# A state-space block whose first half batch has a head of its own, with the row statistics moved from that head into the loop

## The diff under test

The first half batch gets a head written out by hand. Its products no longer go through the two banks of `side` but through the banks of `ps_y`, `ps_a` and `ps_c`, which are unused until the loop. VectorE normalises two of the four row tiles, does the convolution of three of the four channel groups (TensorE that of the first), takes the Relu part of delta, the bf16 parts of the B and C rows, and the softplus sum and delta*u of the first pair; GpSimd does the softplus sum of the second pair in step 1 of the loop. The Exp and Ln of the softplus are done for one pair at a time. TensorE runs 24 bf16 matmuls on a zeroed tile first, with an output that nothing reads. The weights have semaphores by group. The gate products and two C rows of the first half batch move into steps 0 and 1 of the loop, and the diagonal weights of channel groups 1 to 3 are no longer waited for in the head.

The row statistics of half batches 2 to 15 leave the head: the 15 loads into free buffers, the 60 BatchNormStats and 60 aggregates go. In their place, in steps 10 to 16 of each half batch but the last two, ScalarE sums the rows of the tile two half batches ahead (4 Copy and 4 Square passes with `accum_out`, and a few small operations), and VectorE does four small operations in step 20. Half batch 1 has its statistics in the head, by VectorE.

```diff
...
+    BY_DVE = (1, 2, 3)
+    PROJECTED = BY_DVE + (0,)
+    WARM = 24
...
+    FIRST_LATE = {0: (("c", 1), ("c", 2), ("gate", 0), ("gate", 1)), 1: (("gate", 2), ("gate", 3))}
...
+        by_bank = [ps_a[:, 0], ps_a[:, 1], ps_a[:, 2], ps_c[:, :]]
+        wide_y = ps_y[:, :, :].rearrange("p (a b) d -> p a (b d)", a=2)
+        first_delta_bank = [wide_y[:, 0], wide_y[:, 1], ps_c[:, :], ps_a[:, 2]]
...
-            for G in range(1, NH):
-                eng.dma_start(room[G - 1], x_rows[G]).then_inc(x_seen, 16)
...
-            softplus(0, 0)
-            times_x(0, 0)
-            softplus(0, 1)
-            eng.wait_ge(stats_ready, 2)
...
+                if H == 0 and s == 1:
+                    softplus(0, 1)
...
+            def row_statistics(G, s):
+
+                of = slice(TB * G, TB * G + TB)
+                if s in (10, 11):
+                    eng.wait_ge(x_loaded, 16 * G + 16)
+                    for t in (2 * (s - 10), 2 * (s - 10) + 1):
+                        after(eng, row_ops, 2 * TB * (G - 2) + t - 1)
+                        eng.activation(unread[:, t % 2], xt[:, t], ACT.Copy, accum_out=sums[:, t:t + 1]).then_inc(row_ops, 1)
+                elif s == 12:
+                    eng.wait_ge(row_ops, 2 * TB * (G - 2) + TB)
+                    eng.activation(minus_mean[:, :], sums[:, :], ACT.Copy, scale=-1.0 / D).then_inc(ln_steps, 1)
+                    eng.activation(mv[:, of, 0], sums[:, :], ACT.Copy, scale=1.0 / D)
+                elif s in (13, 14):
+                    eng.wait_ge(ln_steps, 5 * G + 1)
+                    for t in (2 * (s - 13), 2 * (s - 13) + 1):
+                        after(eng, row_ops, 2 * TB * (G - 2) + TB + t - 1)
+                        eng.activation(unread[:, t % 2], xt[:, t], ACT.Square, bias=minus_mean[:, t:t + 1],
+                                       accum_out=squares[:, t:t + 1]).then_inc(row_ops, 1)
+                elif s == 15:
+                    eng.wait_ge(row_ops, 2 * TB * (G - 1))
+                    eng.activation(mv[:, of, 1], squares[:, :], ACT.Copy, scale=1.0 / D).then_inc(ln_steps, 1)
+                elif s == 16:
+                    norm_scale(G)
...
+            eng.preload_act_table_set("silu_and_others")
+            for n, k in enumerate(PROJECTED):
+                eng.wait_ge(first_project, n + 1)
+                eng.activation(xin[:, k, PAD:PAD + CH], by_bank[n], ACT.Copy).then_inc(first_xin, 1)
+            eng.wait_ge(first_xin, KI)
+            eng.activation(tail[:, :, :], xin[:, :, CH:CH + PAD], ACT.Copy).then_inc(tail_saved, 1)
+            for n, k in enumerate(BY_DVE):
+                eng.wait_ge(conv_dve, n + 1)
+                eng.activation(xc[:, 0, k], xc[:, 0, k], ACT.Silu).then_inc(first_xc, 1)
+            eng.wait_ge(first_conv, 1)
+            eng.wait_ge(taps_in, 32)
+            eng.activation(xc[:, 0, 0], wide_y[:, 0], ACT.Silu, bias=tab[:, 0, 0:1]).then_inc(xc_ready, 1)
+            eng.preload_act_table_set("natural_log_exp_and_others")
+            wait_filled(eng, 0, "xdbl", 0)
+            eng.activation(xd[3 * BC:XD, :], side[3 * BC:XD, bank_of(0, "xdbl", 0)], ACT.Copy).then_inc(dt_ready, 1)
+            norm_scale(1)
+            for k in (0, 1):
+                first_abs_of(k)
+            eng.wait_ge(first_abs, 2)
+            eng.activation(soft[:, 0:2], soft[:, 0:2], ACT.Exp, scale=-1.0).then_inc(first_exp, 1)
+            eng.wait_ge(first_exp, 1)
+            eng.activation(soft[:, 0:2], soft[:, 0:2], ACT.Ln, bias=one[:, 0:1]).then_inc(first_soft, 1)
...
+                if m == 0:
+                    times_d(0)
+                    norm_rows(1)
+                for name, k in FIRST_LATE.get(m, ()):
+                    read_out(0, name, k)
+                if H + 2 < NH:
+                    row_statistics(H + 2, s)
...
+            eng.wait_ge(warm_set, 1)
+            for n in range(WARM):
+                eng.matmul(ps_a[:, 2], parts[:, 0, 0:P], parts[:, 0], start=True, stop=True)
+            eng.wait_ge(rows_ready, 1)
+            eng.wait_ge(first_rows, 1)
+            for k in range(KD):
+                for t in range(TB):
+                    mm = eng.transpose(wide_y[:, k, t * P:t * P + P], xt[:, t, k * P:k * P + P], ident[:, :])
+                mm.then_inc(first_turn, 1)
+            eng.wait_ge(proj_in, 16)
+            eng.wait_ge(first_u, 1)
+            eng.wait_ge(first_u_dve, 1)
+            for n, k in enumerate(PROJECTED):
+                for kb in range(KD):
+                    mm = eng.matmul(by_bank[n], w_in[:, kb, k * P:k * P + P], u_cols[:, kb], start=kb == 0, stop=kb == KD - 1)
+                mm.then_inc(first_project, 1)
...
+            for tap in range(KC):
+                mm = eng.matmul(wide_y[:, 0], diag_conv[:, 0, tap], xin[:, 0, tap:tap + CH], start=tap == 0, stop=tap == KC - 1)
+            mm.then_inc(first_conv, 1)
...
+            for k in range(KI):
+                eng.matmul(first_delta_bank[k], w_dt[3 * BC:XD, k * P:k * P + P], xd[3 * BC:XD, :],
+                           start=True, stop=True).then_inc(first_delta, 1)
...
-            for G in range(1, NH):
-                eng.wait_ge(x_seen, 16 * (NH - 1))
-                last = norm(G, room[G - 1])
-            last.then_inc(ln_steps, 1)
-            norm_sums(1, OTHER_ROWS)
-            norm_shift(1, OTHER_ROWS)
...
+            for n, k in enumerate(BY_DVE):
+                now = xc[:, 0, k]
+                eng.wait_ge(first_xin, n + 1)
+                eng.tensor_scalar(now, xin[:, k, 0:CH], taps[:, k, 0:1], tab[:, 0, k:k + 1], ALU.mult, ALU.add).then_inc(conv_steps, 1)
+                for tap in range(1, KC):
+                    eng.wait_ge(conv_steps, (KC - 1) * n + tap)
+                    eng.scalar_tensor_tensor(now, xin[:, k, tap:tap + CH], taps[:, k, tap:tap + 1], now,
+                                             ALU.mult, ALU.add).then_inc(conv_steps if tap < KC - 1 else conv_dve, 1)
...
+            eng.tensor_tensor(delta[:, 0, 0:2], delta[:, 0, 0:2], soft[:, 0:2], ALU.add).then_inc(delta_ready, 1)
+            eng.wait_ge(delta_ready, 1)
+            eng.wait_ge(xc_ready, 1)
+            eng.tensor_tensor(du[:, 0, 0:2], delta[:, 0, 0:2], xc[:, 0, 0:2], ALU.mult).then_inc(du_ready, 1)
...
+                if s == 20 and 2 <= H + 2 < NH:
+                    norm_shift(H + 2)
...
```

More of the change, by code:

```diff
@@ L1315, in state_space_block @@
         shift = sb("shift", [P, NH * TB])
+        sums = sb("sums", [P, TB])
+        squares = sb("squares", [P, TB])
+        minus_mean = sb("minus_mean", [P, TB])
+        unread = sb("unread", [P, 2, D], BF16)
         u_cols = sb("u_cols", [P, KD, CH])
@@ L1340, in state_space_block @@
         side = ps("side", [P, 2, CH])
-        room = [hc[:, r].rearrange("p a (t d) -> p (a t) d", d=D) for r in range(RING)]
-        room += [tile[:, 1, 2 * i:2 * i + 2].rearrange("p a (t d) -> p (a t) d", d=D) for tile in (delta, du, xc) for i in range(2)]
-        room += [yg[:, :, :], yo[:, :, :], xr[:, :, :]]
+        by_bank = [ps_a[:, 0], ps_a[:, 1], ps_a[:, 2], ps_c[:, :]]
+        wide_y = ps_y[:, :, :].rearrange("p (a b) d -> p a (b d)", a=2)
+        first_delta_bank = [wide_y[:, 0], wide_y[:, 1], ps_c[:, :], ps_a[:, 2]]
         weights_in, consts, ident0 = sem("weights_in"), sem("consts"), sem("ident0")
         setup, a_exp = sem("setup"), sem("a_exp")
-        x_loaded, x_seen = sem("x_loaded"), sem("x_seen")
+        x_loaded, row_ops = sem("x_loaded"), sem("row_ops")
+        first_rows, first_turn, first_u, first_u_dve = sem("first_rows"), sem("first_turn"), sem("first_u"), sem("first_u_dve")
+        first_project, first_xin, first_conv, conv_steps, conv_dve = (sem("first_project"), sem("first_xin"), sem("first_conv"),
+                                                                     sem("conv_steps"), sem("conv_dve"))
+        first_xc, first_delta, first_abs, first_relu = sem("first_xc"), sem("first_delta"), sem("first_abs"), sem("first_relu")
+        first_exp, first_soft, warm_set = sem("first_exp"), sem("first_soft"), sem("warm_set")
+        taps_in, proj_in, out_in = sem("taps_in"), sem("proj_in"), sem("out_in")
         ln_steps, inv_ready, stats_ready, rows_ready = sem("ln_steps"), sem("inv_ready"), sem("stats_ready"), sem("rows_ready")
@@ L1360, in state_space_block @@
         xr_loaded, y_stored = sem("xr_loaded"), sem("y_stored")
-        NW = 7
-        SETUP = 3 + KI + 2
+        NW = 3
+        SETUP, DIAGS = 4, 5
         def after(eng, sem, count):
@@ L1570, in soft_exps @@
             def soft_exps(G):
+                if G == 0:
+                    eng.wait_ge(first_abs, KI)
+                    eng.activation(soft[:, 2:4], soft[:, 2:4], ACT.Exp, scale=-1.0).then_inc(soft_exp, 1)
+                    return
                 wait_taken(eng, G, "delta", 2)
@@ L1576, in soft_logs, with norm_scale @@
                 eng.wait_ge(soft_exp, G + 1)
```

(124 more changed lines are left out.)

52 lines of the change are left out of this document (16 added, 36 removed).

## The program it belongs to

```python
x = x + _L0_attn_b_ref(_layernorm(x, axis=-1), ...)

def _layernorm(x, axis=-1, eps=1e-05):
    m = jnp.mean(x, axis=axis, keepdims=True)
    v = jnp.var(x, axis=axis, keepdims=True)
    return (x - m) / jnp.sqrt(v + eps)

def _L0_attn_b_ref(x, W_in, conv_w, conv_b, W_x, W_dt, b_dt, A_log, D, W_out):
    ...
    x_and_res = x @ W_in
    x_in, res = jnp.split(x_and_res, 2, axis=-1)
    x_conv = silu(_causal_dw_conv(x_in, conv_w, conv_b))        # 4 taps
    x_dbl = x_conv @ W_x
    dt, Bm, Cm = jnp.split(x_dbl, [DT_RANK, DT_RANK + N_STATE], axis=-1)
    delta = jax.nn.softplus(dt @ W_dt + b_dt)
    A = -jnp.exp(A_log)
    y = _selective_scan(x_conv, delta, A, Bm, Cm, D)   # h = exp(delta*A)*h + delta*B*u ; y = sum(h*C) + u*D
    return y * silu(res) @ W_out
```

## Baseline

| what | value |
|---|---|
| time before, median of 3 runs | 4085.45 us (4085.1 to 4089.49) |
| the profiled execution, own time | 4085.27 us |
| its span | 4083.5 us |
| TensorE, matmul (PE) | 3507.6 us busy, 86% |
| VectorE (DVE) | 2677.4 us busy, 66% |
| GpSimd (POOL) | 2294.7 us busy, 56% |
| ScalarE (ACT) | 1964.8 us busy, 48% |
| delta*u*B by GpSimd, L1459 | 512 operations, 1197.9 us busy, mean 2370 ns |
| exp(delta*A) by ScalarE, L1604 | 1024 operations, 687.6 us busy, mean 690 ns |
| scans by VectorE, L1878 | 1024 operations, 622.6 + 606.9 us busy |

### Profiler output for the unedited kernel

The page is one execution under the profiler, slowest core; times in us unless marked ns, Lnnn a source line. Parts: engine busy times, 40 slices in busy tenths (PEclk is TensorE's granted clock), DMA queues, the critical chain, the costliest instruction groups (busy, mean ns, idle before and its releaser), DMA issues. The chain is left out here.

```text
span 4083.5 us, 43481 instructions
## 1 busy us (share of the span) xinstructions
PE 3507.6 (86%) x14538; PEld 2188.6 (54%) x14538; DVE 2677.4 (66%) x4056; ACT 1964.8 (48%) x3036; POOL 2294.7 (56%) x1270
## 2 busy tenths in 40 slices
PE   6999999962999977888888888888888867299998
PEld 3555555531666643555555555555555555156665
DVE  5555555367721116888999999898889996764111
ACT  3333333250321116777777777777777765122111
POOL 1111111001655415999999999999999991055543
PEclk8999999985999988889999999999899978699999
DMA  1000010061334340000000000000000005134443
GB/s 66 31 31 31 31 36 31 21 214 16 97 105 129 101 141 11 6 16 16 2 15 16 16 16 16 16 16 16 16 11 6 11 11 164 61 76 109 115 114 69
DMA packets 194655, 206.56 MB, mean 51 GB/s; under 512 B 34848, under 2 KB 181152, under 8 KB 194480
## 3 DMA queue, kind: packets, MB, share of 16 engines
q1 hardware_dynamic: 165808, 169.73, 13.1%
q0 software_dynamic: 28672, 34.63, 4.8%
HBM read 152.93 MB, written 51.38 MB: 50 GB/s over the span
## 5 line engine op out<-in xcount | busy, mean ns | idle before, releaser
L1459 POOL TENSOR_TENSOR b_hc<-b_du,b_b_all 128x1024 f32<-128x1024 f32 x512 | 1197.9, 2370 | 56.9 <-PE b_ps_y L1772 41.6
L1604 ACT ACTIVATE b_ps_a<-b_delta,b_a_log 128x512 f32<-128x512 f32 x1024 | 687.6, 690 | 254.7 <-DVE b_hc L1878 251.2
L1878 DVE TENSOR_TENSOR_SCAN b_hc<-b_ps_a,b_carry,b_hc 128x512 f32<-128x512 f32 x512 | 622.6, 1264 | 52.9 <-ACT b_ps_a L1604 48.0
L1878 DVE TENSOR_TENSOR_SCAN b_hc<-b_ps_a,b_hc 128x512 f32<-128x512 f32 x512 | 606.9, 1213 | 64.9 <-ACT b_ps_a L1604 56.7
L1772 PEld LDWEIGHTS b_ps_y<-b_ident,b_hc 128*128 128x128 f32 x4096 | 517.7, 150 | 174.0 <-issue 71.3
L1772 PE MATMUL b_ps_y<-b_ident,b_hc 128*128 128x128 f32 x4096 | 577.8, 288 | 23.6 <-POOL b_hc L1469 23.5
L1893 DVE TENSOR_TENSOR b_hc<-b_hc,b_ps_c 128x1024 f32<-128x1024 f32 x352 | 421.9, 1199 | 44.5 <-PE b_ps_c L1779 43.7
L231 POOL TENSOR_TENSOR a_sq<-a_hs 128x1024 f32<-128x1024 f32 x16 | 30.9, 1932 | 673.0 <-DVE a_hs L506 673.0
L1469 POOL TENSOR_TENSOR b_hc<-b_hc,b_c_some 128x1024 f32<-128x1024 f32 x160 | 378.9, 2368 | 41.0 <-DVE b_carry L1884 36.2
L370 PE MATMUL a_ring<-a_h,a_w_mlp 128*128 128x512 f32 x768 | 344.4, 596 | 5.7 <-DVE a_h L477 5.7
L846 ACT ACTIVATE f_hid<-f_ring,f_b 128x512 f32<-128x512 f32 x128 | 87.9, 687 | 349.5 <-PE f_ring L937 349.5
(11 more groups left out here) (396 smaller groups left out, 5767.7 us busy)
## 6 DMA issues: line engine op xcount, KB each, us to landing
f_w<-in_f_w SPq DMA_DIRECT2D x32, 1024.0 KB, 7.5
g_w<-in_f_w SPq DMA_DIRECT2D x32, 1024.0 KB, 7.6
a_xt<-in_x SPq DMA_DIRECT2D x16, 512.0 KB, 3.3
a_xr<-in_x SPq DMA_DIRECT2D x16, 512.0 KB, 4.4
x<-a_yt SPq DMA_DIRECT2D x16, 512.0 KB, 3.2
f_xt<-x SPq DMA_DIRECT2D x16, 512.0 KB, 4.7
rows_tab<-f_xn SPq DMA_DIRECT2D x16, 512.0 KB, 3.1
b_xt<-x SPq DMA_DIRECT2D x16, 512.0 KB, 3.8
```

What stands on the lines that cost most here:

```text
L1459: eng.tensor_tensor(hc[:, u % RING], du[:, Hu % 2, 2 * i:2 * i + 2], b_all[:, n].unsqueeze(1).broadcast_to([P, 2, CH]), ALU.mult).then_inc ...
L1604: eng.activation(ps_a[:, q % BANKS], delta[:, H % 2, 2 * i + j], ACT.Exp, scale=a_log[:, 2 * i + j, n:n + 1]).then_inc(a_ready, 1)
L1878: eng.tensor_tensor_scan(h, ps_a[:, (2 * m + j) % BANKS], h, first, ALU.mult, ALU.add).then_inc(scanned, 1)
```

## Measured

The edit cost 1.3% of the run time.

| | before | after |
|---|---|---|
| time, median of 4 runs | 4085.27 us (4085.01 to 4089.49) | 4140.08 us (4139.03 to 4141.48) |
| ratio to before, 95% interval | | 1.0132 (1.012 to 1.0143) |
| span of the profiled execution | 4083.5 us | 4139.7 us |
| first delta*u*B on GpSimd (block begins at 1499.1 / 1500.3) | 1586.66 us | 1538.34 us |
| first gated product on VectorE (step 19 of the first half batch) | 1648.06 us | 1610.71 us |

The account below looks back on a forecast made before the run. POOL and the ring behind it were taken to set the loop's length, so an earlier first POOL step comes off the time. 4085.5 - 52 + 2 + 11 to 13 gives about 4047 us, 8 in 10 between 4029 and 4068.

Parts of the forecast that it names:

- The head: Serial chain ahead of the loop: POOL's first step comes about 52 us sooner (13.5, 18, 17.5 and some 3 us).
- between the start of the Silu and the end of delta*u: In the head: 27.7 us become about 10, with one pair waited for and reads shared; 17.5 us saved.
- The four projections: In the head: 1.88 us each, 7.5 us if the clock is up; with convolution and reads about 13, saving 18 us.
- the wait for the statistics of all rows: In the head, before POOL's first step: this wait and the gap since du ended go, 13.5 us saved.
- What the first steps give back: In the loop: POOL's second softplus sum now lies there and gives back about 2 us.
- ScalarE's passes: Loop steps 10 to 14, 14 half batches: 72 us of ACT work, a fifth of it charged.
- its strongest way to a slower kernel: In the loop: ACT's passes delay exponentials and scans one for one, 72 us added against 50 saved, about 4107 us; slower 0.05.
- VectorE's four small operations: In the loop: "some" time, without its own price, within about 13 us that also holds a fifth of ACT's passes.

## Review

### Why the prediction was wrong

The prediction said 4047 us (4029 to 4068), faster, and the changed kernel took 4140.08 us against 4085.27.

**The main cause.** Four operations of VectorE on 128x4 in step 20 of 14 half batches, which refine the inverse deviation and form the shift, lengthen the second half of each, from step 19 to step 3, to 68.2 to 69.0 us, where the kernel before mostly took 61.5: 88.9 us over the 14, more than the shorter head gives. Added alone to the kernel before, on a spare tile, they made it 88 us slower (4173.37 us). Taken from VectorE and given to GpSimd, with all else of the change in place, they made the changed kernel 97 us faster (4043.1 us).

About half of that is a hold between VectorE and GpSimd. The first operation has two inputs in SBUF, the second is an f32 tensor_scalar from SBUF to SBUF; beside a running GpSimd operation they took 1.07 and 2.28 us, ending with GpSimd's operations to within 0.05 us, against 0.16 us where GpSimd was idle. With four TensorReduce operations in their place (they leave out the refinement and the right shift, and took 0.15 to 0.16 us each beside a running GpSimd operation) the kernel took 4089.73 us, 50.4 us less. (The hold itself is 1.07 + 2.28 - 2 x 0.16 = 3.0 us in 14 half batches, 42 us; the rest goes along with the clock, 0.84 instead of 0.80.) The Trainium skill, page "SBUF — State Buffer", section "Who interferes with whom", says that VectorE and GpSimd share one port pair as an exclusive lock, that an operation of VectorE with two SBUF inputs or in a 2-port mode (tensor_scalar can enter one) contends for it, and that tensor_reduce never does on this chip; by that rule, the trace agrees on all three kinds.

The other half comes with the place of the operations. The four reductions, unheld, still cost 47.9 us in step 20 as compared with step 24 (4089.73 against 4041.81 us), and the granted clock of TensorE in the stretch from step 19 to step 3 was 0.84 in one and 0.92 or 0.89 in the other (0.80 in the changed kernel). With them in step 20 TensorE comes out of an idle time of 3.4 to 3.7 us, which ends some 8 us ahead of them, at half the clock in every half batch, so that four matmuls take 3.78 us instead of 1.98 and VectorE waits 2.9 us for the next C rows. The kernel before shows what such a slow group goes with where none of the operations is there: half batches longer by 1.5 to 2.5 us, in four cases. That is a large part of the 3.5 us that the four reductions cost, but not all of it. One reduction of 0.15 us in the same place left the clock at 0.92, and the kernel took 2.4 us more, no more than its runs spread. That four reductions in step 20 go with the lower clock and the longer half batch is measured. The slow group comes ahead of step 20 and is there in the first half batch in any case, so the operations in step 20 can only keep it from going away in later half batches. By what way they do that stays open.

**The head: the mechanism was right, the size nearly.** The prediction brought GpSimd's first step forward by 52 us; it moved from 1586.66 to 1538.34, 48.3 us. Most of what is missing lies between the start of the Silu and the end of delta*u: 14.6 us (1523.59 to 1538.18) where about 10 were forecast. The four projections ran at 2.4 GHz (1.88 us each), the last Silu's start moved from 1545.44 to 1523.59, and the wait for the statistics of all rows was gone.

**What the first steps give back: mis-sized, with a term left out.** The prediction took 2 us for the softplus sum that now lies in the loop, and 1.99 us is what it takes. But of the 48.3 us only 37.4 were left at the first gated product, so 11 us went. The prediction put at nothing the gate products and C rows that the change moves from the head into the loop's first two steps. ScalarE reads these gate products ahead of the exponentials of the next step, and it had to wait for TensorE to form them:

```profile
1552.41 0.60 ACT L1514 ACTIVATE b_sres<-b_side 128x512 f32<-128x512 f32 x1 [3.12 <-PE b_side L1788]
1554.12 0.60 ACT L1514 ACTIVATE b_sres<-b_side 128x512 f32<-128x512 f32 x1 [1.12 <-PE b_side L1788]
1554.62 1.30 ACT L1638 ACTIVATE b_ps_a<-b_delta,b_a_log 128x512 f32<-128x512 f32 x2
1555.34 1.22 DVE L2022 TENSOR_TENSOR_SCAN b_hc<-b_ps_a,b_hc 128x512 f32<-128x512 f32 x1 [7.29 <-ACT b_ps_a L1638]
1561.45 0.13 DVE L2028 TENSOR_REDUCE b_carry<-b_hc 128x2 f32<-128x2 f32 x1
1561.75 2.35 POOL L1472 TENSOR_TENSOR b_hc<-b_hc,b_c_some 128x1024 f32<-128x1024 f32 x1 [5.27 <-ACT b_b_all L1529]
```

VectorE stood still for 7.29 us until its exponentials came, then 2.62 us for a C row, and GpSimd for 5.27 us behind it. (The profile names a B row of ScalarE as the end of GpSimd's wait; by the kernel's code this product waits for VectorE's carry, which ended at 1561.58.) No run put the gate products back into the head, so how the 11 us divide is read from this trace alone. This term alone would have left the kernel faster.

**ScalarE's passes: wrong in size and in kind.** The prediction charged the passes about a fifth of their 72 us, and its strongest way to a slower kernel charged them in full, for 4107 us. They cost nothing: without them the changed kernel took 4139.59 us, 0.5 us less, and the stretch that holds them, step 3 to step 19, is 51.2 us long with and without them. There VectorE and GpSimd are busy for the whole of it, and ScalarE has 4.2 us more to do out of the 14.8 us that it had free (51.2 - 36.4).

**The step that failed** is the one that put "some" of 13 us down for VectorE's four small operations. A fifth of the passes' 72 us is already 14.4, more than the 13 for both, so in the sum these operations cost nothing; measured, they made the loop 88.9 us longer. The prediction gives no price of their own for them; the only rows at hand had them at 0.16 to 0.17 us each in the head, where GpSimd stands still. A stretch of the loop with VectorE busy for 542 of 600 us and GpSimd for 564 should have raised the question of what these two do to each other. It was also not asked whether this half of the half batch is tight: it is the half in which no engine is busy throughout (VectorE 51.3, GpSimd 55.5, TensorE 50.2 of 61.5 us), so that they wait for each other, and in which TensorE's clock already fell (the kernel before shows 62.9 us at 0.86 and 61.5 us at 0.89 for the same work). With the four operations given to GpSimd the kernel took 4043.1 us, near the 4047 that was forecast, but this is luck in part, as misses of the other terms cancel: the head gave 48 us and not 52, the first steps took back 11 and not 2, and ScalarE's passes cost nothing and not 11 to 13.

### What to carry to other kernels

A small operation is priced by the place where it will run, not by the place where it ran alone: in a loop where GpSimd is busy 94% of the time (564 of 600 us), an operation of VectorE with two SBUF inputs, or an f32 tensor_scalar from SBUF to SBUF, ended with GpSimd's operations and not after its own 0.16 us. What helped here was to give such work to GpSimd itself. TensorReduce was not held, so the kind of the operation counts, and its place counts as well: unheld reductions cost nothing to be seen four steps later. The held kinds were not run at that later place. And look at the stretches of a loop one by one: eight passes of ScalarE in a stretch where it had room cost nothing, while 0.64 us of VectorE in a stretch where the engines wait for each other and TensorE's clock falls cost 3.5 us.

### What the runs showed of the hardware that was not expected

- A held VectorE operation need not get its turn when the running GpSimd operation ends. In the kernel before with the four operations added, one was issued at 1655.70 us, 2.0 us ahead of the end of GpSimd's operation, and took 4.37 us, up to the end of the next one, as GpSimd ran three in a row. The Trainium skill ("SBUF — State Buffer", section "Who interferes with whom") says that whoever issues first gets the ports for its whole instruction; here VectorE's operation, issued ahead of GpSimd's next one, was passed over by it, and the measurement decides. It happened once; in the other 13 half batches of that kernel the operation ended with the GpSimd operation that ran when it came (1.06 to 1.07 us).
- GpSimd's operations of 128x1024 showed no cost of it: 2361 ns in the changed kernel against 2370 ns before. Only VectorE's side was held.
- TensorE's clock differs from half batch to half batch for the same work, and its mean alone doesn't give the length. The same 240 matmuls from step 19 to step 3 kept TensorE busy for 48.9 to 55.8 us, at a granted clock of 0.92 down to 0.80. The changed kernel and the one with the four reductions in step 20 repeat one value in nearly every half batch (0.80 and 0.84). The kernel before changes between 0.92, 0.89, 0.86 and 0.84; its half batches of 0.92 and 0.89 are both 61.5 us long, those of 0.86 and 0.84 63.0 to 64.0.
